# One-hots over 128 nodes that may start in the middle of a node tile

**Profiler page.** The page is one execution under the profiler, slowest core; times in us unless marked ns, Lnnn a source line. Parts: engine busy times, 40 slices in busy tenths (PEclk is TensorE's granted clock), DMA queues, the critical chain, the costliest instruction groups (busy, mean ns, idle before and its releaser), DMA issues.

```text
span 772.7 us, 11798 instructions
## 1 busy us (share of the span) xinstructions
PE 693.5 (90%) x3291; PEld 530.0 (69%) x3292; DVE 468.3 (61%) x801; ACT 358.7 (46%) x406; POOL 251.3 (33%) x242
## 2 busy tenths in 40 slices
PE   0548999799999999994999999999999999999994
PEld 0413333233434788692897998989989899898993
DVE  7538799588797445848775654636546365453420
ACT  2539497477697423541353443425434254342310
POOL 1577777767740000001302404115041150411201
PEclk9859999899999899965999999999999999999997
DMA  8899999999991013082655735637356373562100
GB/s 292 305 409 400 399 402 405 401 362 406 406 385 57 1 56 110 1 284 66 232 181 191 244 119 186 196 123 243 109 183 201 131 248 109 167 209 81 43 0 35
DMA packets 72594, 161.83 MB, mean 209 GB/s; under 512 B 6361, under 2 KB 39145, under 8 KB 67576
## 3 DMA queue, kind: packets, MB, share of 16 engines
q1 hardware_dynamic: 51808, 98.52, 36.0%
q0 software_dynamic: 17888, 57.63, 20.5%
q10 hardware_dynamic: 2872, 5.37, 2.0%
HBM read 148.63 MB, written 13.51 MB: 210 GB/s over the span
## 4 chain that ended last, share of the span: by engine, by line
PE 66%; POOL 9%; DVE 8%; issue 6%; DMA 5%; DVEq 2%; ACT 2%; ACTq 0%; POOLq 0%
PE ps L1092 18%; PE ps L1096 17%; PE ps L1094 17%; POOL xg L364 9%; PE ps L1140 8%; DMA xg<-xn_rows,srcT 3%; PE ps L1086 3%; PE ps L1235 2%; DVEq L743 1%; DVE stats L656 1%; DVE onehot L748 1%; DVE gu_l L879 1%; ACT ps L472 1%; DMA x_sb<-in_x_dram 1%; DVE dn_l L879 1%
## 5 line engine op out<-in xcount | busy, mean ns | idle before, releaser
L1140 PE MATMUL ps<-ea,onehot 128*128 128x512 f32 (+1 forms) x386 | 183.2, 623 | 29.0 <-DVE onehot L748 21.5
L364 POOL DMA_INDIRECT xg<-xn_rows,srcT x157 | 150.1, 956 | 71.5 <-issue 45.4
L1092 PE MATMUL ps<-rT_h,gu_h 128*128 128x352 f32 x512 | 165.2, 323 | 0.5 <-DVE rT_l L964 0.5
L1096 PE MATMUL ps<-rT_h,gu_l 128*128 128x352 f32 x512 | 165.4, 323 | 0.0
L1094 PE MATMUL ps<-rT_l,gu_h 128*128 128x352 f32 x512 | 164.7, 322 | 0.0
L1140 PEld LDWEIGHTS ps<-ea,onehot 128*128 128x128 f32 (+1 forms) x386 | 72.9, 197 | 108.8 <-issue 97.7
L408 POOL DMA_INDIRECT out_dram<-y_sb,target x24 | 25.7, 1073 | 285.5 <-DVE y_sb L981 282.6
L724 DVE TENSOR_TENSOR ea<-ea,ps 128x1024 f32<-128x1024 f32 (+1 forms) x79 | 92.2, 1208 | 24.7 <-ACT ps L472 24.7
L472 ACT COPY ps<-xg 128x1024 f32 (+2 forms) x79 | 78.2, 1007 | 56.6 <-DMA xg<-xn_rows,srcT 31.8
L1092 PEld LDWEIGHTS ps<-rT_h,gu_h 128*128 128x128 f32 x512 | 96.1, 188 | 1.5 <-DVE rT_l L964 1.0
L1096 PEld LDWEIGHTS ps<-rT_h,gu_l 128*128 128x128 f32 x512 | 97.0, 189 | 0.0
(11 more groups left out here) (189 smaller groups left out, 846.3 us busy)
## 6 DMA issues: line engine op xcount, KB each, us to landing
ea<-in_edge_attr_dram SPq DMA_DIRECT2D x39, 1024.0 KB, 8.1
raw<-in_L_ffn_w_gate_dram SPq DMA_DIRECT2D x32, 512.0 KB, 3.7
raw<-in_L_ffn_w_up_dram SPq DMA_DIRECT2D x32, 512.0 KB, 5.4
raw<-in_L_ffn_w_down_dram SPq DMA_DIRECT2D x32, 512.0 KB, 4.2
xg<-xn_rows,srcT POOLq DMA_INDIRECT x157, 9.8
x_sb<-in_x_dram SPq DMA_DIRECT2D x3, 768.0 KB, 6.7
xn_rows<-xn ACTq DMA_DIRECT2D x3, 768.0 KB
out_dram<-x_sb SPq DMA_DIRECT2D x1, 2304.0 KB
```

The costliest lines, as they stand in the source:

```text
L364: pool.indirect_dma_start(xg[0:parts, slot, j, :], None, xn_dram[:, :], bass.IndirectOffsetOnAxis(ap=srcT[0:parts, g, j:j + 1], axis=0)).t ...
L1092: pe.matmul(o, lh, rh, start=first, stop=False, skip_group_check=True)
L1096: ins = pe.matmul(o, ll, rh, start=False, stop=last, skip_group_check=True)
L1140: pe.matmul(acc, onehot[0:parts, j, :], ea[0:parts, r, j, :], start=(j == 0), stop=(j == width - 1)).then_inc(s_seg, J // width)
```

**Starting point.**

| | before |
|---|---|
| median of 3 runs (lowest, highest) | 774.9 us (772.12, 776.7) |
| profiled execution, time / span | 774.73 us / 772.7 us |
| mean granted TensorE clock | 0.953 |
| busy PE / PEld / DVE / ACT / POOL | 693.5 / 530.0 / 468.3 / 358.7 / 251.3 us |
| first gather starts | 25.3 us |
| first one-hot starts | 37.2 us |
| last product of the edges starts | 246.3 us |
| first turn of `agg` starts | 248.5 us |

**Task.**

```python
x1250x512, src20000, dst20000 (sorted), edge_attr20000x512   # dst = int(1250 * uniform ** 2)
msg = relu(layernorm(x)[src] + edge_attr)
agg = segment_sum(msg, dst, num_segments=1250)
h = layernorm(x) + agg
h = relu(h @ W1 + b1) @ W2 + b2
...                                  # residual, batch norm over the nodes, added to x
x = x + moe(layernorm(x))            # 8 experts, top 2, 512 -> 1024 -> 512
```

**Modification.** A step whose destinations all lie less than 128 above the start of the half tile (64 nodes) of its lowest one makes one unit, over 128 nodes from the tile's or the half tile's first. `nodes` holds the node numbers twice: as they are, and with the first half of each tile raised by 128, so that a window that starts in the middle of a tile covers its second half and the first half of the next, each at its own place in the tile. The accumulator is then added to the one or two tiles it belongs to, each time multiplied by a column of `sides`: 1, or 0 for the nodes of the other tile. What a step needs (first column, units, tile, tiles to add to, column of `sides`) is computed for all steps before the loop, by small operations of VectorE, and loaded to registers in each step: five loads on VectorE instead of two, two on TensorE as before. The addition stands in a loop of its own over one or two tiles.

```diff
@@ -139,6 +139,8 @@
         before = sb("before", [P, P], F16)
         ones = sb("ones", [P, P], F16)
         node = sb("node", [P, NP], F16)
+        nodes = at("nodes", O_G + 96 * KB, [2 * NP], F16)
+        sides = at("sides", O_G + 101 * KB, [4])
         onehot = sb("onehot", [P, J, P])
         tok_i = sb("tok_i", [P, NT], I32)
         tok = sb("tok", [P, NT])
@@ -151,8 +153,11 @@
         srcT = sb("srcT", [P, NSTEP, J], I32)
         span = sb("span", [NSTEP, 2])
         span_i = sb("span_i", [1, 2, NSTEP], I32)
-        span_f = sb("span_f", [1, 2, NSTEP])
-        span_v = sb("span_v", [1, 2, NSTEP], I32)
+        span_f = at("span_f", O_G + 93 * KB, [4, NSTEP])[0:1]
+        half_i = at("half_i", O_G + 94 * KB, [NSTEP], I32)[0:1]
+        tile_s = at("tile_s", O_G + 94 * KB + KB // 2, [2, NSTEP])[0:1]
+        plan = at("plan", O_G + 95 * KB, [5, NSTEP])[0:1]
+        span_v = at("span_v", O_G + 102 * KB, [5, NSTEP], I32)[0:1]
         vecs = sb("vecs", [4 * KD, P])
         vecT = sb("vecT", [P, 4, KD])
         rw = sb("rw", [NX, D])
@@ -697,14 +702,44 @@
             fresh(dve.tensor_copy(dstT[:, :, :], ps[:, 5, 0:J * NSTEP].rearrange("p (j g) -> p g j", j=J)))
             dve.wait_ge(s_tps, 2)
 
-            link(dve.tensor_copy(span_i[:, :, :], ps[0:1, 6, 0:2 * NSTEP].rearrange("p (t g) -> p t g", t=2)))
-            link(dve.tensor_scalar(span_v[:, :, :], span_i[:, :, :], 7, None, ALU.arith_shift_right))
-            link(dve.tensor_copy(span_f[:, :, :], span_v[:, :, :]))
-            dve.tensor_scalar(span_v[:, :, :], span_f[:, :, :], float(NT - 1), None, ALU.min).then_inc(s_spanv, 1)
+            bounds = ps[0:1, 6, 0:2 * NSTEP].rearrange("p (t g) -> p t g", t=2)
+            fresh(dve.tensor_copy(span_f[:, 1, :], bounds[:, 1, :]))
+            link(dve.tensor_copy(span_i[:, :, :], bounds))
+            fresh(dve.tensor_scalar(half_i[:, :], span_i[:, 0, :], 6, None, ALU.arith_shift_right))
+            link(dve.tensor_scalar(span_v[:, 0:2, :], span_i[:, :, :], 7, None, ALU.arith_shift_right))
+            fresh(dve.tensor_copy(span_f[:, 0, :], half_i[:, :]))
+            link(dve.tensor_copy(tile_s[:, :, :], span_v[:, 0:2, :]))
 
             for g, (a, b) in enumerate(GROUPS):
                 normed(dve, g, b)
                 dve.tensor_copy(agg[:, a:b, :], xn[:, a:b, :]).then_inc(s_agg0, 1)
+            halves, most = span_f[:, 0, :], span_f[:, 1, :]
+            fits, more = span_f[:, 2, :], span_f[:, 3, :]
+            offset, windows, tile, pieces_of, side = (plan[:, k, :] for k in range(5))
+            fresh(dve.scalar_tensor_tensor(out=fits, in0=halves, scalar=-float(P // 2), in1=most, op0=ALU.mult, op1=ALU.add))
+            link(dve.tensor_scalar(tile_s[:, :, :], tile_s[:, :, :], float(NT - 1), None, ALU.min))
+            fresh(dve.tensor_scalar(fits, fits, float(P), None, ALU.is_lt))
+            fresh(dve.tensor_copy(tile, tile_s[:, 0, :]))
+            fresh(dve.scalar_tensor_tensor(out=side, in0=tile_s[:, 0, :], scalar=-2.0, in1=halves, op0=ALU.mult, op1=ALU.add))
+            link(dve.tensor_tensor(more, tile_s[:, 1, :], tile_s[:, 0, :], ALU.subtract))
+            fresh(dve.tensor_tensor(side, side, fits, ALU.mult))
+            link(dve.tensor_tensor(pieces_of, more, fits, ALU.mult))
+            fresh(dve.tensor_scalar(offset, tile, float(P), None, ALU.mult))
+            link(dve.tensor_tensor(windows, more, pieces_of, ALU.subtract))
+            fresh(dve.tensor_scalar(pieces_of, pieces_of, 1.0, None, ALU.add))
+            fresh(dve.tensor_scalar(windows, windows, 1.0, None, ALU.add))
+            fresh(dve.scalar_tensor_tensor(out=offset, in0=side, scalar=float(NP), in1=offset, op0=ALU.mult, op1=ALU.add))
+            link(dve.memset(sides[:, 0:1], 1.0))
+            fresh(dve.tensor_scalar(side, side, 2.0, None, ALU.mult))
+            fresh(dve.memset(sides[:, 1:2], 0.0))
+            fresh(dve.tensor_scalar(sides[:, 2:3], tok[:, 0:1], float(P // 2), None, ALU.is_ge))
+            link(dve.tensor_scalar(sides[:, 3:4], tok[:, 0:1], float(P // 2), None, ALU.is_lt))
+            dve.tensor_copy(span_v[:, :, :], plan[:, :, :]).then_inc(s_spanv, 1)
+            fresh(dve.tensor_copy(nodes[:, 0:NP], node[:, :]))
+            later = nodes[:, NP:2 * NP].rearrange("p (c h n) -> p c h n", h=2, n=P // 2)
+            first_node = node[:, :].rearrange("p (c h n) -> p c h n", h=2, n=P // 2)
+            fresh(dve.tensor_scalar(later[:, :, 0, :], first_node[:, :, 0, :], float(P), None, ALU.add))
+            link(dve.tensor_copy(later[:, :, 1, :], first_node[:, :, 1, :]))
             link(dve.tensor_scalar(valid[:, :], tok[:, :], float(N), None, ALU.is_lt))
             fresh(dve.tensor_scalar(nobody[:, :], tok[:, 0:1], float(NP + 1), None, ALU.add))
             fresh(dve.scalar_tensor_tensor(out=tok1[:, :], in0=tok[:, :], scalar=1.0, in1=valid[:, :],
@@ -725,31 +760,49 @@
                                       ps[:, 4 + h * HJ:4 + h * HJ + n, :], ALU.add).then_inc(s_sum, HALVES if width < J else 1)
 
             unit = dve.alloc_register("unit")
+            added = dve.alloc_register("added")
             behind = dve.alloc_register("behind")
+            pieces_behind = dve.alloc_register("pieces_behind")
+            side_behind = dve.alloc_register("side_behind")
             dve.reg_mov(unit, 1)
+            dve.reg_mov(added, 1)
             dve.reg_mov(behind, 0)
+            dve.reg_mov(pieces_behind, 1)
+            dve.reg_mov(side_behind, 0)
 
             def accumulate(u):
 
                 k = dve.snap(behind, min_val=0, max_val=NT - 1)
-                dve.wait_ge(s_seg, u * J)
-                dve.wait_ge(s_acc, u)
-                a = agg[:, bass.ds(k, 1), :].rearrange("p a d -> p (a d)")
+                q = dve.snap(side_behind, min_val=0, max_val=2)
+                n = dve.snap(pieces_behind, min_val=1, max_val=2)
                 b = ps[:, bass.ds((u + 1) % 2, 1), :].rearrange("p a d -> p (a d)")
-                dve.tensor_tensor(a, a, b, ALU.add).then_inc(s_acc, 1)
+                with dve.Fori(0, n) as i:
+                    until = dve.snap(added, min_val=1, max_val=2 * NSTEP * NT)
+                    a = agg[:, bass.ds(nc.s_assert_within(k + i, 0, NT - 1, skip_runtime_bounds_check_because="tiles of the step"
+                                                          ), 1), :].rearrange("p a d -> p (a d)")
+                    own = sides[:, bass.ds(nc.s_assert_within(q + i, 0, 3, skip_runtime_bounds_check_because="two sides"), 1)]
+                    dve.wait_ge(s_seg, u * J)
+                    dve.wait_ge(s_acc, until)
+                    dve.scalar_tensor_tensor(out=a, in0=b, scalar=own, in1=a, op0=ALU.mult, op1=ALU.add).then_inc(s_acc, 1)
+                    dve.reg_add(added, added, 1)
 
             def segment(g, width=J):
-
-                lo, hi = (dve.value_load(span_v[0:1, k, bass.ds(g, 1)], min_val=0, max_val=NT - 1) for k in (0, 1))
-                with dve.Fori(lo, hi + 1) as k:
+                offset, windows, tile, pieces_of, side = (
+                    dve.value_load(span_v[0:1, k, bass.ds(g, 1)], min_val=lowest, max_val=highest)
+                    for k, lowest, highest in ((0, 0, 2 * NP - P), (1, 1, NT), (2, 0, NT - 1), (3, 1, 2), (4, 0, 2)))
+                with dve.Fori(0, windows) as w:
                     u = dve.snap(unit, min_val=1, max_val=NSTEP * NT)
+                    column = nc.s_assert_within(offset + w * P, 0, 2 * NP - P,
+                                                skip_runtime_bounds_check_because="windows end with the last tile")
                     for j in range(width):
                         dve.wait_ge(s_seg, u * J - (J - 1) + j)
-                        dve.tensor_tensor(onehot[:, j, :], node[:, bass.ds(k * P, P)],
+                        dve.tensor_tensor(onehot[:, j, :], nodes[:, bass.ds(column, P)],
                                           dstT[:, bass.ds(g, 1), j].broadcast_to([P, P]), ALU.is_equal
                                           ).then_inc(s_hot, J // width)
                     accumulate(u)
-                    dve.reg_mov(behind, k)
+                    dve.reg_mov(behind, tile + w)
+                    dve.reg_mov(pieces_behind, pieces_of)
+                    dve.reg_mov(side_behind, side)
                     dve.reg_add(unit, unit, 1)
 
             dve.wait_ge(s_agg0, len(GROUPS))
@@ -776,8 +829,8 @@
                     split_low(0)
                 segment(step(ROUNDS - 1, r), J if g < NFULL else 1)
             accumulate(dve.snap(unit, min_val=1, max_val=NSTEP * NT + 1))
-            products = dve.snap(unit, min_val=1, max_val=NSTEP * NT + 1)
-            dve.wait_ge(s_acc, products + 1)
+            all_added = dve.snap(added, min_val=1, max_val=2 * NSTEP * NT)
+            dve.wait_ge(s_acc, all_added)
             dve.sem_inc(s_agg, 1)
 
             def aggregate_low(a, b):
@@ -1125,14 +1178,20 @@
 
 
             unit = pe.alloc_register("unit")
```

(14 more changed lines are left out.)

**Predicted.** The prediction took gather supply to bound the edge loop: last gather issued near 222 us, about 9 us to land, about 8 us of work, ending near 240 instead of 248.5 us; hence 767 us, range 760 to 776.

**Outcome.** Run time went up by 9.6%.

The change makes the kernel slower: 849.35 us (849.13 to 849.61) against 774.95 us, a ratio of 1.0964 with a 95% interval of 1.0931 to 1.0997. All of it lies in the edge loop. The first turn of `agg`, which follows the loop, starts at 324.2 us instead of 248.5 us, 75.7 us later. What follows takes 522.8 us of the span instead of 524.2 us (847.0 - 324.2 and 772.7 - 248.5).

The account below looks back on a forecast made before the run.

Parts of the forecast that it names:

- three more register loads per step on VectorE: Edge loop, VectorE: an added cost of about 0.3 us per load, partly hidden by the 2.35 us adds.
- the supply: Edge loop: edge rows and gathered rows, 1 MB each per step, arrive at 5.0 us a step, whatever the compute does.
- 8 to 9 us won: Tail of the edge loop: the stage ends near 240 us instead of 248.5 with nine units less.
- The loop around the addition: Edge loop, VectorE: a cost set against the gain, unsized in the prediction; an experiment's theory put about 0.8 us a step.
- The small operations ahead of the loop: VectorE before the edge loop: about 5 us, fitting in its 7 us wait for the first gather.
- The way to the other side: Edge loop: loads and inner loop add over 1.5 us per VectorE step, giving about 781 us; slower by over 0.5% 0.15.
- TensorE's clock: Edge loop, the experiments' rival: fewer products halve the clock, units take 6.3 us instead of 3.7; no chance given.

**Why the prediction was wrong.**

The prediction was 767 us, 760 to 776, and faster; measured were 849.35 us. Main cause: VectorE's sequencer. The change took nine units of products out of the edge loop and paid with three more register loads in each of the 40 steps, and with a longer body of the loop, whose code is fetched again in every round. With its five numbers a step packed into two loads and all else of the change kept, the kernel took 775.66 us, against 773.4 us of the kernel before and 849.35 us of the changed one. Of the 75.7 us by which the edge loop ended later, 13.5 are stalls at the turns of VectorE's loop; nearly all the rest lies in the longer steps.

- **The step that failed: "three more register loads per step on VectorE, about 0.3 us each ... I estimate 4.5 to 5 us a step, just within the supply".** The 0.3 us is the record of the load itself, 303 ns in the median. But a load comes with register arithmetic and an assertion on the same sequencer, and the loads follow each other 0.72 us apart. Five need 3.6 us; the adds of 2.35 us, behind which the two of before were hidden, can't cover that. The trace of the kernel before showed the spacing already: two loads of one step start at 216.98 and 217.72 us, 0.74 us apart. VectorE sat idle for 1.8 us before the first one-hot, and an ordinary step took 6.22 us, where the four gathers of a step are issued in 5.0 us. Three unused loads alone, put into the kernel before, moved the end of the edge loop from 248.5 to 294.1 us and the time to 816.0 us. The other way round, the changed kernel with two loads a step (and by that a shorter body) ended the loop at 250.2 instead of 324.2 us. The Trainium skill, page "DMA: Bandwidth & Descriptors", section "Latency and other measured facts", gives a `tensor_load` a floor of about 600 ns. The record here is shorter, 298 ns at the least and 303 ns in the median; the spacing of 0.72 us is what the step pays, and the measurement decides.

- **A step that was missing: code.** At each of the three turns of VectorE's loop the changed kernel stalled for 4.3, 5.2 and 4.0 us with nothing to wait for, 13.5 us together, while packets came on the instruction queue. In the built program the loop's body has 396 instructions of VectorE instead of 260 and ends at its number 548 instead of 371. That it is the place of the code was shown by moving it: the kernel before with three more loads (body up to 452) had 0.2 us at the turn, and with 72 tiny memsets ahead of its loop (up to 524) 8.6 to 10.5 us and 848.5 instead of 816.0 us. The Trainium skill, page "Runtime: NRT & Kernel Launch", section "Instruction fetch mechanics", tells of an instruction memory of 512 instructions for most engines, more for TensorE, refilled in blocks of 256, and of a fetch when a branch goes to a block outside the two that it holds. By that rule a body that reaches into a third block is fetched anew in each round, and the runs agree: bodies that end at 371, 452, 462 and 463 turn without such a stall, those that end at 520, 524 and 548 have one. The compiled programs are 10 to 20 instructions shorter at that place (up to 444 without a stall, 510, 514 and 529 with one), so where exactly the boundary lies is not shown.

- **The size of the gain, "8 to 9 us won".** The prediction let the last gather land 9 us after 222 us and the stage end 8 us after that, near 240 us. With the nine second units left out of the kernel before, and nothing added, the edge loop ended at 246.0 us, 2.5 us earlier. The last gather was issued at 221.25 us, and the last three took 10.5 us to land in the median; the term that was too small is the 8 us behind it, which measured 14. It held one step's work, but several steps were still in flight, and TensorE passed them at 3.7 us each. From the last issue to the end it is 24.7 us, about as in the kernel before (248.5 - 224.12 = 24.4): the gain is no more than the 2.9 us by which the last gather was issued earlier.

- **The smaller terms.** The loop around the addition costs 0.38 us a step: without it ordinary steps took 5.86 us instead of 6.24. The additions with a factor take 751 ns instead of 687, about 3 us in all (50 x 0.06). The small operations ahead of the loop did fit in the wait, as forecast: 5.4 of its 7.0 us are left. (The first add starts at 35.9 instead of 34.4 us, but it is ScalarE's copy that comes late, and that waited for the first gather.) Even with its loads packed, the changed kernel needs 4.5 us for an ordinary step of VectorE and 5.8 us or more for one with two additions, and ends the loop at 250.5 us. So the 2.5 us are gone there as well; which of these terms took them was not measured.

- **The way to the other side was named, and taken for the less likely one.** If loads and inner loop added over 1.5 us to a step, the prediction said, the step would take 5.5 us and the kernel 781 us; being slower had a chance of 0.15. The step took 6.2 us, and the stalls at the turns came on top, which no term of the prediction held.

- **TensorE's clock was a consequence.** The granted clock fell to 0.79 to 0.83 in windows of the edge loop, the engine having been left waiting; a unit took 6.29 us at the low of its two levels, 1.2 GHz, instead of 3.7 us at 2.4 GHz. But steps with units at the full clock took 6.22 us too, and those at the low one up to 6.7: with some nine such steps I estimate about 4 us. In the changed kernel with two loads a step, with the same products, the clock stayed at 0.96 over the span.

**What to carry to other kernels.**

Count a loop's step on the sequencer as well as on the engine: a number read from memory into a register costs 0.72 us here, more than a plain addition of 128 x 512 (0.69 us), and is free only as long as the instructions ahead of it cover it. Pack such numbers into one word and take them apart in registers. And watch the length and the place of an unrolled loop's body: as soon as the instruction queue moves packets in every round, each turn costs microseconds, and harmless instructions ahead of the loop can bring that about. Before taking work off an engine, take it out for a trial with nothing in its place: here the whole prize was 2.5 us.

**What the hardware showed unexpectedly.**

- 72 memsets of one column ahead of a loop, all of them in idle time, made the kernel 32.5 us slower (816.0 to 848.5 us) through 28.5 us of stalls at three turns.
- The stall at a turn was 4.0 to 5.4 us in two kernels whose loop ends at instruction 548 and 520, and 8.6 to 10.5 us in the one that ends at 524. There each turn stalls twice in a row, first for 3.8 to 5.8 us, then for 4.8 to 5.3 us. Why a second one comes there, and not in the other two, is open.
- The arithmetic that unpacks two words takes few instructions: the packed form's body has 316, 80 less than that of the changed kernel with its five loads.
